# Cross-interaction kernel: two late p parts, a w1 piece and the loads of chunk 1 in another order

### Which function is being tuned?

```python
# x_emb (512, 39, 16), W0 (128, 39*39), W1 (128, 128*39)
x = x_emb
outs = []
for W in (W0, W1):
    last = x.shape[1]
    inter = (x[:, :, None, :] * x_emb[:, None, :, :]).reshape(B, last * F, D)
    x = jnp.einsum('bid,hi->bhd', inter, W)
    outs.append(x.sum(axis=-1))
return jnp.concatenate(outs, axis=-1)
```

### What does the change do?

At the head, the three first rows of x for chunk 1 are loaded behind all of W0 and behind the fourth row of chunk 0, instead of ahead of them; VectorE and TensorE do the products of chunk 0 whole before `product(1, 0)` and `pairs(1, 0)`, and the first load of GpSimd waits for the rows of chunk 1 instead of the last piece of W0. At the end, ScalarE makes the first two high parts of p within its round of the last chunk, ahead of the copy of the transposed x1 of chunk 14, and the second piece of W1 behind the copy of the last x1; VectorE makes the first two low parts of p ahead of the low part of that piece.

```diff
--- before.py
+++ after.py
@@ -259,10 +259,10 @@
 
             load_three(0)
             load_w0(0)
-            load_three(1)
             load_fourth(0)
             load_w0(1)
             load_w0(2)
+            load_three(1)
             load_fourth(1)
             sp.wait_ge(squares_zero, 1)
             sp.dma_start(sq_first[0:SQ, :, :], x_first[:, :].rearrange("p (c n) -> p c n", n=CW))\
@@ -314,7 +314,7 @@
             pool.memset(sq_first[:, :, :], 0.0).then_inc(squares_zero, 1)
             pool.memset(blocks[:, :, :, :, :], 0.0).then_inc(blocks_zero, 1)
 
-            pool.wait_ge(w0_loaded[2], 16)
+            pool.wait_ge(first_loaded[1], 16)
             load_squares(0)
             place_squares(WHOLE)
             load_squares(1)
@@ -421,6 +421,9 @@
                 if c + 1 < CHUNKS:
                     high(c + 1, 0)
                     high(c + 1, 1)
+                else:
+                    late_p_to_high(0)
+                    late_p_to_high(1)
                 turned_to_sbuf(c - 1)
                 if c == 2:
 
@@ -430,13 +433,10 @@
                     p_to_sbuf(c - 2, g)
                 if c + 2 == CHUNKS:
                     late_w1_to_high(0)
-                elif c + 1 == CHUNKS:
-                    late_w1_to_high(1)
                 if c % PER_PIECE == 2 and c // PER_PIECE + 1 < PIECES:
                     square(c // PER_PIECE + 1)
-            late_p_to_high(0)
             x1_to_sbuf(CHUNKS - 1)
-            late_p_to_high(1)
+            late_w1_to_high(1)
             for g in range(GROUPS):
                 p_to_sbuf(CHUNKS - 2, g)
             turned_to_sbuf(CHUNKS - 1)
@@ -529,11 +529,11 @@
             dve.memset(s_tile[:, :, :].bitcast(F32), 0.0).then_inc(places_zero, 1)
             product(0, 0)
             sum_w0(0)
-            product(1, 0)
             product(0, 1)
             sum_w0(1)
             product(0, 2)
             sum_w0(2)
+            product(1, 0)
             product(1, 1)
             product(1, 2)
             product(2, 0)
@@ -561,9 +561,9 @@
                     late_w1_to_low(0)
                 if c % PER_PIECE == 0 and c // PER_PIECE < PIECES:
                     low_squares(c // PER_PIECE)
-            late_w1_to_low(1)
             late_p_to_low(0)
             late_p_to_low(1)
+            late_w1_to_low(1)
             late_p_to_low(2)
             late_p_to_low(3)
             late_w1_to_low(2)
@@ -668,9 +668,9 @@
             for n in range(WARM):
                 pe.matmul(x1_acc[1][:, :], x1[:, 0:P], x1[:, :], start=True, stop=True)
             pairs(0, 0)
-            pairs(1, 0)
             pairs(0, 1)
             pairs(0, 2)
+            pairs(1, 0)
             squares(0)
             pairs(1, 1)
             turn_x1(0)
```

### What did one profiled run look like?

The page is one execution under the profiler, slowest core; times in us unless marked ns, Lnnn a source line. Parts: engine busy times, 40 slices in busy tenths (PEclk is TensorE's granted clock), DMA queues, the critical chain, the costliest instruction groups (busy, mean ns, idle before and its releaser), DMA issues.

```text
span 149.2 us, 2264 instructions
## 1 busy us (share of the span) xinstructions
PE 143.2 (96%) x823; PEld 104.8 (70%) x823; DVE 123.9 (83%) x117; ACT 99.7 (67%) x169; POOL 27.5 (18%) x53
## 2 busy tenths in 40 slices
PE   6989999999999999999999999999999799999993
PEld 3234446668687767868786776778677699999992
DVE  3477879799999999998999999999863799999500
ACT  3104255777788895698849599685949999985301
POOL 8001045310441404405043040312000000000000
PEclk9999999999999999999999999999999999999999
DMA  4999989796968769684958868224000001000101
GB/s 153 348 357 320 357 344 287 242 311 178 293 208 315 209 277 289 205 329 119 354 156 308 275 192 321 103 62 134 0 0 2 0 4 70 0 4 0 35 0 35
DMA packets 9994, 26.85 MB, mean 180 GB/s; under 512 B 2732, under 2 KB 5804, under 8 KB 8192
## 3 DMA queue, kind: packets, MB, share of 16 engines
q1 hardware_dynamic: 7568, 22.31, 44.6%
q0 software_dynamic: 2416, 4.41, 9.4%
HBM read 23.09 MB, written 0.52 MB: 158 GB/s over the span
## 4 chain that ended last, share of the span: by engine, by line
PE 88%; DMA 4%; DVE 3%; ACT 2%; issue 1%; SPq 1%; ACTq 0%
PE x_acc L588 21%; PE p_acc L641 13%; PE x_acc L603 8%; PE x_acc L602 8%; PE x_acc L601 8%; PE turned L627 4%; DMA x_in<-x_rows 4%; PE x_acc L617 3%; PE out_acc L662 3%; PE x_acc L664 3%; PE x_acc L663 3%; PE x_acc L662 3%; PE out_acc L663 3%; PE out_acc L664 3%; DVE w_low L518 1%; ACT p L366 1%
## 5 line engine op out<-in xcount | busy, mean ns | idle before, releaser
L475 DVE TENSOR_TENSOR z<-x_in 128x1024 f32<-128x1024 f32 x31 | 37.7, 1223 | 6.6 <-DMA x_in<-x_rows 3.3
L343 ACT ACTIVATE z_high<-z 128x1024 fp32r<-128x1024 f32 x26 | 27.5, 1057 | 19.7 <-DVE z L475 19.5
L480 DVE TENSOR_TENSOR z_low<-z,z_high 128x1024 fp32r<-128x1024 f32 x26 | 31.4, 1222 | 0.0
L311 POOL DMA_DIRECT2D s_tile<-sq_high x28 | 14.2, 514 | 65.1 <-PE x_acc L617 30.6
L588 PE MATMUL x_acc<-z_whole,w_whole 128*128 128x512 f32 x50 | 25.5, 621 | 0.0
L366 ACT ACTIVATE p<-p_acc 128x320 f32<-128x320 f32 x64 | 22.7, 453 | 0.0
L523 DVE TENSOR_TENSOR p_low<-p,late 128x1024 fp32r<-128x1024 f32 x18 | 21.0, 1220 | 1.6 <-ACT late L400 1.5
L641 PE MATMUL p_acc<-blocks,x1t 64*128 64x160 f32 x256 | 21.7, 309 | 0.0
L603 PE MATMUL x_acc<-z_high,w_low 128*128 128x512 f32 x52 | 20.4, 392 | 0.0
L602 PE MATMUL x_acc<-z_low,w_high 128*128 128x512 f32 x52 | 20.4, 391 | 0.0
L601 PE MATMUL x_acc<-z_high,w_high 128*128 128x512 f32 x52 | 20.3, 390 | 0.0
(11 more groups left out here) (64 smaller groups left out, 208.8 us busy)
## 6 DMA issues: line engine op xcount, KB each, us to landing
x_in<-x_rows SPq DMA_DIRECT2D x14, 1024.0 KB, 5.7
w_in<-w SPq DMA_DIRECT2D x13, 192.0 KB, 6.3
s_tile<-sq_high POOLq DMA_DIRECT2D x28, 72.0 KB, 2.2
x_in<-x_rows SPq DMA_DIRECT2D x2, 768.0 KB, 5.5
blocks<-x_groups SPq DMA_DIRECT2D x64, 20.0 KB, 2.5
x_sq<-x_squares POOLq DMA_DIRECT2D x5, 256.0 KB, 6.6
s_tile<-sq_low POOLq DMA_DIRECT2D x14, 72.0 KB, 5.1
landed<-w SPq DMA_DIRECT2D x2, 256.0 KB, 6.2
```

Of the source, the lines that this page charges most:

```text
L343: act.activation(z_high[:, tiles, :], z[:, tiles, :], ACT.Copy).then_inc(high_done[s], 1)
L475: dve.tensor_tensor(to, second, first, ALU.mult).then_inc(product_done[s], 1)
L480: dve.tensor_tensor(z_low[:, tiles, :], z[:, tiles, :], z_high[:, tiles, :].bitcast(F32), ALU.subtract).then_inc(low_done[s], 1)
```

### What were the times without the change?

| what | value |
|---|---|
| median of three runs | 151.03 us (150.72 to 151.19) |
| profiled execution, its own time | 151.3 us |
| its span | 149.2 us |
| TensorE matmul busy | 143.2 us (96%) |
| VectorE busy | 123.9 us (83%) |
| ScalarE busy | 99.7 us (67%) |
| share of TensorE in the chain that ended last | 88% |
| DMA, mean over the span | 180 GB/s |

### What did the forecast say?

TensorE, busy 143.2 of 149.2 us, was taken to bound the kernel. The end's 1.5 + 0.1 us and the head's 0.3 us summed to 1.9 us, giving 149.1 us, taken as 149.2; the range was 148.6 to 150.0.

### Did it help?

The edit saved 0.52% of the run time.

The changed kernel takes 150.17 us (149.94 to 151.24), against 151.03 us (150.72 to 151.19). The ratio is 0.9948, with a 95% interval from 0.9922 to 0.9973: it is faster by 0.5%, about 0.8 us, and not by the 1.8 us that were forecast. Both medians are of five executions, not of three. The profiled execution took 149.94 us with a span of 148.0 us, against 151.3 us and 149.2 us.

A forecast was written before the change was run, and what follows sets the result against it.

The forecast's parts named there:

- The end: Last chunk to late layer: TensorE's two waits go, late layer starts near 115.95 instead of 117.49, 1.5 us, perhaps 0.1 more.
- The copy behind them: ScalarE's copy at 111.14, behind two high parts of about 1.1 us each: about 0.25 us later, unnoticed by TensorE.
- The first loads: Head: same bytes in another order, so chunk 1's rows land near 11.5 us, when W0's last piece did.
- The way to the other side: Head: chunk 1's rows land 2 to 3 us after 11.5, TensorE stands still, 151.6 us; slower was given 0.03.
- only TensorE's waits at the two ends matter: Whole kernel: TensorE is busy 143.2 of 149.2 us, so only its waits at the two ends can be won.
- the 0.3 us of the head: Head: the squares of chunk 0, which began at 14.9, follow matmuls ending at 14.5, a gain put at 0.3 us.
- the forecast of the head: Head: chunk 1's product takes 1.23 us, its matmuls run 12.8 to 14.5, chunk 0's squares follow; 0.3 us won.

### Why the gain was half of what was forecast

The main cause of the measured outcome: the new order at the end of the kernel was worth 1.7 us, and the new order at the head gave back 0.9 us of it. With the head undone and the end kept, the kernel took 149.30 us; with both, 150.17 us; with the head alone, 152.37 us. The head loses because SyncE's load of chunk 3's x now leaves at 10.05 us instead of 12.13, ahead of GpSimd's load at 11.27 of the x from which the squares of chunk 2 are made. That load lands at 18.7 us, and TensorE stands 1.16 us at 28 us for those squares. With chunk 3's load held to 11.99 us the other landed at 17.16, the wait was gone, and the kernel took 148.87 us. The new wait of GpSimd, for the rows of chunk 1 instead of the last piece of W0, has its part too: with the old wait the load of the squares left at 9.47, landed at 17.12, and the kernel took 148.89 us.

Point by point:

- **The end, forecast at 1.5 us and perhaps 0.1 more: right.** The first two high parts of p were to fill ScalarE's idle 1.94 us, and did. The copy behind them, forecast 0.25 us later, came 0.09 us later, counted from `layer1` (the six matmuls at `L651`). Relative to `layer1`, the late layer (`L662` on) began 1.5 us sooner: 116.53 - 114.77 = 1.76 us, against 117.49 - 114.20 = 3.29 us before. By the end of the span the gain was 1.8 us, a little over the 1.6 forecast.
- **The first loads: right in kind, a little off in size.** The forecast had the rows of chunk 1 land near 11.5 us, as the bytes ahead of them are those that lay ahead of the last piece of W0. They were there at 10.99, and TensorE's lead at the squares of chunk 0 was 0.54 us instead of 0.3 (the forecast's own times, 14.5 and 14.9, give 0.4). The way to the other side that the forecast named, these rows 2 to 3 us late, did not happen.
- **The step that failed: that only TensorE's waits at the two ends matter, so a lead won at the head lasts.** The forecast took this from TensorE being busy 143.2 of 149.2 us, and carried the 0.3 us of the head to the end of the kernel with no wait in between. The profile before had a row against it: the weight load for chunk 2's squares waited 0.8 us for the placed squares, and their matmul began at 27.55 us. The margin there was nil: that execution lost 0.26 us at this place already, compared with the kernel that had the end changed alone. That one began TensorE's unbroken work 0.28 us later (9.77 against 9.49) and still reached `layer1` at 114.17 against 114.20. So the 0.3 us of the head could not pass that point unless the squares came earlier too. The placed squares are a chain of their own (load, squaring, low part, three small transfers) that starts with a transfer at 11.3 us and takes 17 us. I counted what the new order does to TensorE and VectorE, and not what it sets free: chunk 0's buffer, hence a load of 1 MB, 2.1 us sooner, on the DMA engines that the squares also need.
- **The term of the sum that was missing** is that wait. In the profiled executions: +0.54 us of lead, -1.11 us lost between there and `layer1`, +1.77 us at the end, together 1.2 us, which is 149.2 - 148.0.

The wait shown at the matmul is less than what it costs. From the last pairs of chunk 2 to the first split matmul behind the squares, six traces took 2.05 us where the weight load waited 0 or 0.28 us for the squares, 2.09 us where it waited 0.59, 2.31 at 0.81 (before), 3.48 at 1.99 (the changed kernel) and 3.67 at 2.18 (the head alone). So some 0.55 us of the weight load's wait cost nothing here, and all beyond it was lost: 0.26 us before and 1.43 us in the changed kernel.

When the squares are taken care of, the forecast of the head holds: holding chunk 3's load took the changed kernel to 148.87 us, and asking for the squares 1.8 us sooner to 148.89 us, against the 149.30 us of the end alone; by the ratios these are 0.2 and 0.5 us under it. For the second the intervals of the ratios lie just apart (0.9841 to 0.9870 against 0.9871 to 0.9898); for the first they overlap (0.9833 to 0.9913).

The Trainium skill, page "DMA: Bandwidth & Descriptors", section "Issuing engines are not separate DMA queues", says that transfers issued by the scalar, sync or gpsimd engine run on the same 16 DMA engines and interleave. The trace agrees: with chunk 3's load held, SyncE's queue took 64.4% and GpSimd's 39.2% of the same 16 engines in the one microsecond from 14 to 15 us. The same 256 KB load took 7.4 us from issue to landing with chunk 3's load sent 1.2 us ahead of it, and 6.1 us with that load sent 1.0 us behind it; but it took 7.65 us when it was asked for at 9.47, with chunk 3's load 0.85 us behind it.

What stays open: why the kernels with the new head spread more from one execution to the next (with the head alone four took 151.9 to 152.4 us and two 153.9 and 154.1, against 150.8 to 151.4 before) was not shown, as only one execution of each has a trace. It was not TensorE's clock: the granted clock was 1.0 in every execution of the head alone. Two such traces, of the changed kernel and of the head alone, had the squares land 0.5 us apart, with 0.4 us between their matmuls on them. A landing that varies, with no margin behind it, would give such a spread; that is argued and not shown, and it cannot be all: with chunk 3's load held, where the squares are early, one execution still took 150.38 us against 148.4 to 149.1 for four others.

### What carries over to other kernels?

Before counting a lead of the bounding engine as won, look for the next place where it takes something from a chain that it does not drive, and read the margin there: here a wait of 0.8 us on the weight load, with no wait shown on the matmul, meant that the margin was used up. When a reordering frees a buffer sooner, list the transfer that this releases and what is asked for right behind it. Where a diff has two separable halves, forecast and measure each alone: here one gave 1.7 us and the other took back half of it.

### What was unexpected of the hardware?

A load of 256 KB from GpSimd's queue took 6.1 to 7.65 us to land in six traces, while SyncE's queue kept the 16 DMA engines busy (95.7 to 119.3% of them in each microsecond from 10 to 15 us of the changed kernel, by the profile's count, which can pass 100%). In the changed kernel none of its bytes moved until 15 us, 3.7 us after its issue at 11.27, and in the kernel with chunk 3's load held none until 14 us, 3 us after its issue at 11.02. Between these two, chunk 3's load 1.2 us ahead or 1.0 us behind came with 1.3 us of flight. The flight was 7.45 and 7.6 us in the two traces with chunk 3's load ahead of it and the new wait of GpSimd, and 6.4 and 6.8 us in the two with the old head. When the load was asked for at 9.47, ahead of chunk 3's load by 0.85 us, it still took 7.65 us, so the flight does not follow from the order of these two loads alone; that other transfers in flight count as well is likely, but which and how much was not taken apart.
